# A long convolution's matmuls, written out strip by strip or as a loop over four strips on TensorE

### What is the reference?

```python
up = (u @ w_in + b_in).transpose(0, 2, 1)
uc = lax.conv_general_dilated(up, sf_w[:, None, :], (1,), [(KSIZE - 1, KSIZE - 1)], feature_group_count=3 * d, ...)[..., :l] + sf_b[None, :, None]
x0, x1, v = jnp.split(uc, 3, axis=1)
k = _implicit_filter(...).T
v = v * x1
n = 2 * l
y = jnp.fft.irfft(jnp.fft.rfft(v, n=n) * jnp.fft.rfft(k, n=n), n=n)[..., :l]
v = y + v * filt_bias[None, :, None]
out = (v * x0).transpose(0, 2, 1)
return out @ w_out + b_out
```

### What does the change do?

`long_conv` alone changes. TensorE's matmuls are written as a loop with eight turns of four strips. A loop's instructions must name the same addresses in every turn, so VectorE copies the part of R for each strip (128 x 8 x 56) into one of four fixed buffers, the taps were in four fixed buffers already, and each strip's results go to one of four PSUM banks, which ScalarE empties after every strip into one large buffer Y. Y is sent to HBM in four parts. TensorE waits on semaphores for the copy, for the bank and for the taps of each strip, and clears each after its wait.

```diff
             @block.sync
             def _(sp):
                 for g in range(STRIPS, strips.n):
-                    sp.wait_ge(strip_used, g - STRIPS + 1)
+                    sp.wait_ge(group_done, g - STRIPS + 1)
                     strips.load(sp, g)
+
+            @block.vector
+            def _(dve):
+                for g in range(strips.n):
+                    wait(dve, group_done, g - STRIPS + 1)
+                    nc.vector.tensor_copy(Rs[g % STRIPS][:], R[:, g * STRIP:(g + 1) * STRIP]).then_inc(staged[g % STRIPS], 1)
 
             @block.tensor
             def _(pe):
-                for g in range(strips.n):
-                    pe.wait_ge(strips.loaded[g % STRIPS], 16 * (g // STRIPS + 1))
-                    for i in range(SPS):
-                        bank, at = divmod(g * SPS + i, SETS)
-                        for lag in range(LAGS):
-                            j0 = JOFF - GAP * lag
-                            for q in range(QUADS):
-                                c = i * QUADS + q
-                                mm = nc.tensor.matmul(PS[32 * q:32 * q + NI, bank, at * OW:(at + 1) * OW], R[:, g * STRIP + c, j0:j0 + NI],
-                                                      strips.buf[g % STRIPS][:, c, :, lag], start=(lag == 0), stop=(lag == LAGS - 1))
-                    mm.then_inc(strip_used, 1)
+
+                with pe.Fori(0, strips.n // STRIPS):
+                    for b in range(STRIPS):
+                        pe.wait_ge(staged[b], 1)
+                        pe.sem_clear(staged[b])
+                        pe.wait_ge(freed[b], 1)
+                        pe.sem_clear(freed[b])
+                        pe.wait_ge(strips.loaded[b], 16)
+                        pe.sem_clear(strips.loaded[b])
+                        for i in range(SPS):
+                            for lag in range(LAGS):
+                                j0 = JOFF - GAP * lag
+                                for q in range(QUADS):
+                                    c = i * QUADS + q
+                                    mm = nc.tensor.matmul(PS[32 * q:32 * q + NI, b, i * OW:(i + 1) * OW], Rs[b][:, c, j0:j0 + NI],
+                                                          strips.buf[b][:, c, :, lag], start=(lag == 0), stop=(lag == LAGS - 1))
+                        mm.then_inc(group_done, 1)
 
             @block.scalar
             def _(act):
...
+                for g in range(strips.n):
+                    act.wait_ge(group_done, g + 1)
                     for q in range(QUADS):
+                        rows = slice(32 * q, 32 * q + NI)
+                        op = nc.scalar.copy(Y[rows, g * SPS:(g + 1) * SPS], PS[rows, g % STRIPS, 0:SPS * OW].rearrange("p (s n) -> p s n", n=OW))
+                        if q == QUADS - 1 and g + STRIPS < strips.n:
+                            op.then_inc(freed[g % STRIPS], 1)
```

More of the change, by code:

```diff
@@ L1544, in long_conv @@
     nc, PS = core.nc, core.PS
-    strip_used, y_ps, y_sb, y_out = (core.sem("lc_" + n) for n in "strip_used y_ps y_sb y_out".split())
-    SETS = 512 // OW
-    BANKS = D // (QUADS * SETS)
+    group_done, y_sb, y_out = (core.sem("lc_" + n) for n in "group_done y_sb y_out".split())
+    staged = [core.sem(f"lc_staged{k}") for k in range(STRIPS)]
+    freed = [core.sem(f"lc_freed{k}") for k in range(STRIPS)]
     SPS = STRIP // QUADS
+    SLOTS = D // QUADS
+    PARTS = 4
+    PER_PART = strips.n // PARTS
     with ExitStack() as st:
-        Y = [st.enter_context(nc.sbuf_tensor(f"lc_Y{k}", [P, SETS, OW], F32)) for k in range(BANKS)]
+        Rs = [st.enter_context(nc.sbuf_tensor(f"lc_R{k}", [P, STRIP, NJ], F32)) for k in range(STRIPS)]
+        Y = st.enter_context(nc.sbuf_tensor("lc_Y", [P, SLOTS, OW], F32))
         with nc.Block() as block:
@@ L1573, in _ @@
             @block.scalar
             def _(act):
-                for bank in range(BANKS):
-                    act.wait_ge(strip_used, (bank + 1) * SETS // SPS)
-                    for q in range(QUADS):
[L1578 to L1584, removed]
@@ L1585, in _ @@
-                act.wait_ge(y_out, 16 * QUADS * BANKS)
+                for b in range(STRIPS):
+                    act.sem_inc(freed[b], 1)
+                dst = core.y_dram.rearrange("(s q) (m n) -> q m s n", q=QUADS, n=OW)
+                for g in range(strips.n):
+                    act.wait_ge(group_done, g + 1)
+                    for q in range(QUADS):
+                        rows = slice(32 * q, 32 * q + NI)
+                        op = nc.scalar.copy(Y[rows, g * SPS:(g + 1) * SPS], PS[rows, g % STRIPS, 0:SPS * OW].rearrange("p (s n) -> p s n", n=OW))
+                        if q == QUADS - 1 and g + STRIPS < strips.n:
+                            op.then_inc(freed[g % STRIPS], 1)
+                    if (g + 1) % PER_PART == 0:
+                        part, slots = g // PER_PART, slice((g + 1 - PER_PART) * SPS, (g + 1) * SPS)
+                        act.drain().then_inc(y_sb, 1)
+                        act.wait_ge(y_sb, part + 1)
+                        for q in range(QUADS):
+                            act.dma_start(dst[q, :, slots], Y[32 * q:32 * q + NI, slots]).then_inc(y_out, 16)
@@ L1588, in conv_out @@
+                act.wait_ge(y_out, 16 * QUADS * PARTS)
 def conv_out(core, VB, X0):
```

### What does the profiler show before the change?

The page is one execution under the profiler, slowest core; times in us unless marked ns, Lnnn a source line. Parts: engine busy times, 40 slices in busy tenths (PEclk is TensorE's granted clock), DMA queues, the critical chain, the costliest instruction groups (busy, mean ns, idle before and its releaser), DMA issues. The chain is left out here.

```text
span 1848.6 us, 30004 instructions; the slowest of 8 cores (1828.4 to 1848.6 us)
## 1 busy us (share of the span) xinstructions
PE 1524.4 (82%) x12544; PEld 976.7 (53%) x12544; DVE 937.9 (51%) x1802; ACT 641.6 (35%) x1099; POOL 39.7 (2%) x118
## 2 busy tenths in 40 slices
PE   6743999999999777999989999874443689878996
PEld 2611333333332335899978999443442345475556
DVE  5643888888881038643386432760001354355536
ACT  3610656566568422111111110450001345334433
POOL 0200000000000000000000000000000000000000
PEclk9865999999999878999999999986677798789979
DMA  5231001101000021211112110407772200110001
GB/s 166 99 112 61 20 25 39 32 30 37 25 7 7 27 82 46 69 57 46 40 49 70 48 57 12 121 22 224 230 233 59 91 1 1 36 62 1 1 1 59
DMA packets 78527, 111.13 MB, mean 60 GB/s; under 512 B 15420, under 2 KB 64924, under 8 KB 78135
## 3 DMA queue, kind: packets, MB, share of 16 engines
q1 hardware_dynamic: 71762, 106.95, 18.8%
q10 hardware_dynamic: 6630, 2.27, 0.5%
HBM read 97.73 MB, written 11.15 MB: 59 GB/s over the span
## 5 line engine op out<-in xcount | busy, mean ns | idle before, releaser
L921 DVE TENSOR_REDUCE a0s_mx<-PS 128x1 f32<-128x512 f32 (+2 forms) x608 | 342.2, 618 | 93.4 <-PE PS L969 88.3
L944 ACT ACTIVATE a0s_PT<-PS 128x1024 f32<-128x1024 f32 (+7 forms) x384 | 277.6, 761 | 225.6 <-PE PS L986 179.6
L969 PE MATMUL PS<-a0s_KS,a0s_QS 97*128 97x512 bf16 (+2 forms) x608 | 200.6, 373 | 0.6 <-DVE a0s_mx L921 0.4
L986 PE MATMUL PS<-a0s_QS,a0s_KS 100*128 100x512 bf16 (+3 forms) x640 | 172.2, 345 | 29.6 <-DMA a0s_QS<-a0s_mrow 27.9
L1002 PE MATMUL PS<-a0s_PT,a0s_VU 128*17 128x384 f32 (+3 forms) x1856 | 183.2, 416 | 0.0
L1243 PE MATMUL PS<-f_B,f_w_hi 128*128 128x448 f32 x384 | 142.8, 372 | 21.2 <-DVE f_B L501 14.1
L1569 PE MATMUL PS<-strip,R 128*24 128x32 f32 x4608 | 77.5, 241 | 91.9 <-issue 90.9
L1244 PE MATMUL PS<-f_B,f_w_hi 128*128 128x448 f32 x384 | 141.6, 369 | 0.0
L1245 PE MATMUL PS<-f_B,f_w_lo 128*128 128x448 f32 x384 | 141.5, 369 | 0.0
L1284 ACT ACTIVATE f_tmp<-PS,f_sh 128x448 f32<-128x448 f32 x64 | 40.7, 636 | 276.1 <-PE PS L1245 276.1
L1569 PEld LDWEIGHTS PS<-strip,R 128*24 128x24 f32 x4608 | 72.5, 130 | 97.1 <-issue 97.1
(11 more groups left out here) (255 smaller groups left out, 2323.9 us busy)
## 6 DMA issues: line engine op xcount, KB each, us to landing
strip<-kpad SPq DMA_DIRECT2D x32, 1152.0 KB, 7.1
f_raw<-in_h SPq DMA_DIRECT2D x32, 512.0 KB, 3.4
qk_parts<-a0p_parts SPq DMA_DIRECT2D x24, 256.0 KB, 2.9
f_raw<-in_w SPq DMA_DIRECT2D x16, 256.0 KB, 2.6
a0s_QS<-qk_parts SPq DMA_DIRECT2D x16, 192.0 KB
a0s_KS<-qk_parts SPq DMA_DIRECT2D x16, 192.0 KB
a_wqkv<-in_wqkv SPq DMA_DIRECT2D x2, 1536.0 KB, 10.7
f_w<-in_l_w SPq DMA_DIRECT2D x2, 1364.0 KB
```

The costliest lines, as they stand in the source:

```text
L921: nc.vector.tensor_reduce(mx[h % 2][:, q, j:j + 1], ps[:, 0:w], AX_X, ALU.max).then_inc(p1_read, 1)
L944: nc.scalar.activation(PT[kt % NPT][:, 1024 * g + lo:1024 * (g + 1)], src[:, lo:1024], ACT.Exp).then_inc(exp_done, 1)
L969: nc.tensor.matmul(ps[:, 0:w], qs[0:STK, q * P:(q + 1) * P], ks[0:STK, j * T0:j * T0 + w], start=not diag, stop=True, skip_group_check=dia ...
L986: mm = nc.tensor.matmul(ps[:, lo - qc * T0:T0], KS[h % RING][:, kt * P:(kt + 1) * P], QS[h % RING][:, lo:(qc + 1) * T0], start=not diag, s ...
```

### How long did it take before?

| | |
|---|---|
| time, median of 3 runs | 1850.96 us (1841.41 to 1857.05) |
| the profiled execution: span of the slowest core | 1848.6 us |
| spans of the 8 cores | 1828.4 to 1848.6 us |
| TensorE matmul busy, whole span | 1524.4 us (82%) |
| VectorE, ScalarE busy, whole span | 937.9 us, 641.6 us |
| first and last matmul of `long_conv` | 1239.1 us, 1407.3 us |
| DMA, whole span | 111.13 MB, mean 60 GB/s |

### What happened to the run time?

Run time went down by 1.6%.

| | before | after |
|---|---|---|
| time, median | 1854.01 us (4 runs) | 1819.06 us (4 runs, 1814.55 to 1821.25) |
| ratio to before, 95% interval | | 0.9839 (0.9811 to 0.9867) |
| profiled execution, slowest core | 1848.6 us (core 1) | 1812.8 us (core 7) |
| mean of the 8 cores' spans | 1836.3 us | 1802.8 us |
| first to last matmul of `long_conv`, mean of 8 cores | 167.8 us (165.4 to 170.4) | 140.7 us (138.4 to 142.5) |

The change makes the kernel 1.6% faster, 1.3 to 1.9% by the interval. The stage's length in the table is taken on each core, from the start of its first matmul to the start of its last. It shrank by 27.1 us in the mean, most of the 33.5 us by which the mean span of the cores fell.

A forecast was written before the change was run, and what follows sets the result against it. The prediction took TensorE's instruction supply to bound the long convolution, with the strips' transfers next: 39 us less in the stage, some 6 us given back, net 33 us less, 1818 us, range 1798 to 1893.

The forecast's parts named there:

- What bounds the stage before: Long convolution before the change: TensorE bound by instruction supply, idling 2 to 5 us before each 128-matmul burst, 90.9 us in 35 gaps.
- The loop's body, 1152 matmul and weight-load records, stays in the engine after its first pass: TensorE's loop in the long convolution: four and a half packets, run eight times; whole loop then needs five or six packets.
- the prediction's other case: TensorE's loop: nothing survives the branch, some 45 packets instead of 36, roughly 45 us more, 1896 us; slower given 0.32.
- The transfers of the taps take over as the bound: Long convolution with the loop: strips' transfers, 33.0 MB, keep it above its 77.5 us of matmuls; end 39 us earlier.
- The pace of the transfers: Strips' transfers in the long convolution: full engines 296 GB/s and 112 us; at nine tenths, 124 us, to about 1366.
- The cost of staging, semaphores and the loop: Long convolution: copies of R before the first matmul, each strip's semaphore work and the loop cost some 6 us.

### Why was the prediction right?

The prediction was 1818 us, 33 us less than before; measured were 1819.06 us. The main cause of the measured outcome is that TensorE no longer fetches its instructions again in every strip. The proof is the changed kernel with its loop written out and all else kept: it took 1853.0 us, 1.0006 of the kernel before (0.9965 to 1.0046), while the loop took 1819.06 us, 0.9839 of it. The instruction queue moved 99 packets before, 67 with the loop, and 99 with it written out, and with the loop none of them came once its second turn was under way. The prediction had the cause and the next bound right; two terms of its sum were mis-sized and offset each other in part, and the nearness of the total is partly luck.

- **What bounds the stage before.** The prediction read the idle time of 2 to 5 us before each burst of 128 matmuls as instruction supply. Right in kind, though 2 to 5 us was read too high: the 35 gaps on that core run from 0.9 to 4.9 us, with a mean of 2.6. With only a quarter of the taps loaded in the kernel before, the gaps were still there, mostly 1.3 to 1.9 us each, and the packets were still 99. They were no hidden waits for taps. In both kernels exactly one packet starts between each burst and the next.
- **The loop's body, 1152 matmul and weight-load records, stays in the engine after its first pass.** Right: after one turn in bursts, the second of its eight turns ran 576 matmuls in 9.21 us without a gap on the slowest core. It was a bet, since no trace of before had a loop. With a body twice as long (2304 records, four turns of eight strips) nothing of it was still there when its turn came again: 105 packets, bursts in all turns, 1861.88 us, 1.0055 of the kernel before (1.0027 to 1.0082). That is on the slower side, as the prediction's other case had it, though its 1896 us was priced for eight turns of the shorter body. (The stated range ended at 1893 us, just short of that case's own time.) The Trainium skill, "Advanced Engine Details and Errata", ISA Cache, states 128KB on TensorE in lines of 16KB. The measurements agree with the line, 1.62 MB in 99 packets being 16.4 KB each, and are consistent with the size: a body of four and a half packets stayed and one of nine did not, so that they set it between the two and do not single out eight. The same section also states "Only 2 cache lines!"; on TensorE the measurement is against that, since more than four packets stayed.
- **The transfers of the taps take over as the bound.** Right in kind: the wait that ends last is now the taps' transfer (60.2 us), and with the loads of taps cut to a quarter the changed kernel's stage fell from 140.7 to 80.6 us. This is also why the stage did not fall to the length of its matmuls.
- **The pace of the transfers: mis-sized.** The prediction divided 228 GB/s by the DMA engines' 77% share, got 296 GB/s, and took nine tenths, 266 GB/s. In the loop's turns three to seven 96% busy engines gave 255 GB/s, which by the same division is 266 GB/s at most. So its nine tenths came to the rate of full engines, and needed them full from start to end. They were not: the refills took 137 us and not 124, from 1238.9 us to the start of the last strip's matmuls at 1376.1 us, or 241 GB/s for their 33.0 MB. All transfers together ran at 239 and 241 GB/s in the first two turns, with the engines 84% busy, and at 185 GB/s (65%) in the last 12.6 us, when no new load was issued. That made the stage's gain smaller than foretold.
- **The cost of staging, semaphores and the loop: 6 us, mis-sized the other way.** With the transfers as the bound they hardly show: with a quarter of the taps, where nothing else is in the way, the gap at each turn is 0.28 us. Ahead of the first matmul it is 1.86 instead of 1.07 us. With the loop written out the same parts did cost 5.2 us in the stage, 173.0 against 167.8 us, of which the matmul busy time explains 3.7 (81.2 against 77.5 us); that they vanish with the loop because the engine waits for taps anyway is argued, not shown.
- **The sum.** The foretold 33 us less (39 in the stage, 6 of them given back) met 30 us by the ratio of the times, and 35 us between the medians. The stage gave 27.1 us. In the profiled executions another 6.8 us of the fall in the mean span lie behind the stage, 429.1 to 422.3 us from its last matmul to the end. Of these 1.2 us belong to the change: the wait from there to the first matmul of `conv_out` fell from 13.9 to 12.7 us; it was 12.5 us with the loop written out, and still 13.9 us in the kernel before with a quarter of the taps. The rest is not put down to the change: that last kernel, which has the same code behind the stage as before, took 424.5 us, and single cores of one run range from 414 to 435 us. So the closeness of 1818 to 1819.06 us is partly luck: the stage fell 6 us short of its foretold 33.

### What carries over to other kernels?

Where TensorE waits for "issue" before bursts of equal count, divide its records by the packets of the instruction queue: if one packet is one burst, a loop can give most of the waiting back, provided that its body is short enough to stay: here four and a half packets did and nine did not, and the longer loop was slower than no loop, so the length is worth a run of its own. A loop needs fixed addresses; a copy of 0.4 us a strip on an idle engine bought them here. Before counting the whole of the waits as gain, find what stands next: with a quarter of the taps the loop saved 52 us of the stage, with all of them 27, so the taps' transfers took back 25, and the next step would be fewer bytes for each strip, no longer TensorE.

### What did the runs show of the hardware?

- Data transfers lengthen the waits for instruction fetches. The period from burst to burst in the kernel before was 4.66 us in the mean (167.8 us for 36 bursts) beside transfers at 228 GB/s, and 3.7 us (132.6 for 36) with a quarter of the taps, beside some 70 to 80 GB/s.
- A loop body too long to stay is worse than the same code written out: the stage with the body of 2304 records took 186.1 us against 173.0 us, with 4.9 to 6.5 us idle at each of three returns, in which two instruction packets came in instead of one. The return of the body that stayed had 0.28 us ahead of it.
- A share of DMA busy time is no linear measure of room: from 77% to 96% the rate rose from 228 to 255 GB/s, 12% for a quarter more busy time.
- The granted clock was higher where TensorE paused less. In the changed kernel's second turn it was 0.97, and with a quarter of the taps 1.00 from the second turn on (all the time at 2.4 GHz). In the kernel before it was 0.68 in the middle of the stage on the slowest core and up to 0.79 on others; with a quarter of the taps, where the pauses are shorter, it was 0.77 and 0.78 on two cores and 0.90 to 0.98 on six. The matmuls themselves did not get shorter by it: their mean was 241 ns in the kernel before and 240 ns in the changed one with a quarter of the taps.
